# Inverse roots of four layer norms and a rms norm by a power on GpSimd, in a two-layer kernel on one core

## The chip, the cores and the metric

The kernel runs on one core of a Trainium2 chip. The metric is the device time of one execution in microseconds, as the median of several runs. Engines go by the names of the profile: PE is TensorE's matmuls (PEld its weight loads), DVE is VectorE, ACT is ScalarE, POOL is GpSimd, SP is SyncE, which issues most of the DMAs.

## The reference

Two transformer layers on x of [2, 1024, 128], in fp32. Each has six modulation vectors from a conditioning vector (shift, scale and gate, for the attention and for the feed-forward part).

```python
def _layernorm(x, axis=-1, eps=1e-05):
    m = jnp.mean(x, axis=axis, keepdims=True)
    v = jnp.var(x, axis=axis, keepdims=True)
    return (x - m) / jnp.sqrt(v + eps)
...
def rms_norm(x, gamma):
    n = jnp.sqrt(jnp.sum(x * x, axis=-1, keepdims=True))
    return gamma * (x / jnp.maximum(n, 1e-12)) * x.shape[-1] ** 0.5
...
h = _layernorm(x, axis=-1) * (1 + ca) + sa
x = x + ga * _L0_attn_ref(h, ...)      # rms_norm, then linear attention on second-order Taylor features, 8 heads of 16
h = _layernorm(x, axis=-1) * (1 + cb) + sb
x = x + gb * _L0_ffn_ref(h, ...)       # top 2 of 8 experts, gated units with a sigmoid-gelu, weighted sum
...
h = _layernorm(x, axis=-1) * (1 + ca) + sa
x = x + ga * _L1_attn_ref(h, ...)      # 16 heads of 8; only the 34 queries of largest |q|_1 attend, the others give 0
h = _layernorm(x, axis=-1) * (1 + cb) + sb
x = x + gb * _L1_ffn_ref(h, ...)       # top 1 of 8 expert matrices
```

The deviations, `sqrt(v + eps)` and the root in `rms_norm`, are what the change computes in another way.

## The kernel before

Everything stays in SBUF between the two layers. A batch of 1024 tokens is 8 tiles of 128 tokens, held as `x_sb` with tokens on the partitions; products take 512 tokens at a time. For each batch b (0 and 1) the work is cut into stages: **A** layer norm 0, rms norm, projections, Taylor features and their state; **B** linear attention's output, folded output weights, residual; **C** layer norm 1 and the router; **D** sixteen steps (half a batch times an expert) of the first experts (gate and up products at L573, down product at L583, ACT's two activations at L896 and L900); **E** layer norm 2 and layer 1's projections; **F** selection of 34 queries by five rounds of MAX8, FIND_INDEX8 and MATCH_REPLACE8 on DVE (L1334, L1337, L1340); **G** attention of the selected queries, five chunks, each with a masked score row and a softmax on ACT (L931, L936), and the way back to the tokens with wo1 (L705); **H** layer norm 3 and the second router (L719, L538); **I** the second experts (L736 on PE, L1445 on DVE) and their bias (L551).

The four layer norms are one pattern over three engines. DVE's `norm` takes statistics of 8 tiles (L1147), aggregates them (L1152) and adds epsilon (L1154), which gives the variances of a batch as one 128x8 tile in `sd[:, b, 0]`. ACT's `deviations` takes the root (L759) into `sd[:, b, 1]`; DVE waits for it, makes the reciprocal (L1157, `sd[:, b, 2]`) and the shift (L1158, `sd[:, b, 3]`). Then DVE scales four tiles (L1161, `xn`) and ACT the other four (L764, `normalise`); PE transposes `xn` (L387), and ACT applies the modulation (L771). The rms norm of stage A goes alike: PE sums the squares into a PSUM bank (L430, key "ss"), ACT takes the root from there (L800), DVE clamps it (L1172), takes the reciprocal (L1173) and multiplies by the root of 128 (L1174); ACT's `heads` (L811) then scales the projections of L436 by it. ACT loads a table whenever its next function isn't in the loaded one: roots, exponentials and gelus need different ones.

GpSimd sets constants up at the start, then multiplies gates into weights ("folds", L1040 and L1045: layer 0's `wout0g`, `downg`, `dbiasg`, later layer 1's `wo1g`, `bo1g`, `ewg`, `ebg`), clears a tile and adds a bias to the residual of each batch in stage F (L1077).

Each engine runs its instructions in order. That order is planned: the table `TIMES` gives each stage of each batch a start and an end, each step in a stage stands at a fraction of it (`yield 0.05`), and `follow` sorts the steps of ACT, DVE and GpSimd by these times, while `lead` does so for PE and also looks at PSUM banks. So the times in `TIMES` only set orders; engines meet by semaphores (`ln_var`, `ln_sd`, `ln_shift`, `ln_xn`, `rms_ready`, and one for every PSUM bank by `ready` and `freed`).

Of the kernel before, what the change touches and what calls it, by code (L numbers as in the profile page):

```python
# [6 lines left out]
ALU = mybir.AluOpType  # L7
# [6 lines left out]
P = 128  # L14
B, N, D = 2, 1024, 128
TB = N // P
# [41 lines left out]
TIMES = {("A", 0): (9.87, 52.65), ("B", 0): (54.36, 66.95), ("C", 0): (71.1, 85.7), ("D", 0): (84.77, 142.9),  # L58
# [67 lines left out]
def adaln_two_layers(nc, a, out):  # L126
    with ExitStack() as ctx:
# [15 lines left out]
        sd = sb("sd", [P, B, 4, TB])  # L143

# [229 lines left out]
        N_CONST = 4 + 2 + 3 + 3 + 3 * NF + 4  # L374
        FOLD = [B, B * (2 + NQ), B * (4 + NQ), B * (5 + 2 * NQ)]
        DMAS_C, DMAS_MOD, DMAS_W0, DMAS_MOE, DMAS_W1, DMAS_FFN1 = 2, 2, 4, 10, 8, 9
        N_IDENT = 4
# [376 lines left out]
        def _(act):  # L754
            fn = nc.scalar.activation

            def deviations(i, b):
                act.wait_ge(ln_var[i], b + 1)
                fn(sd[:, b, 1, :], sd[:, b, 0, :], ACT.Sqrt).then_inc(ln_sd[i], 1)  # L759

# [23 lines left out]
            def stage_a(b):  # L784
                yield 0.015
                deviations(0, b)
# [12 lines left out]
                ps = ready(act, ("ss", b))  # L799
                freed(fn(rms[:, b, 0, :], ps[:, 0:TB], ACT.Sqrt), ("ss", b))  # L800
# [74 lines left out]
            def stage_c(b):  # L875
                yield 0.05
                deviations(1, b)
                yield 0.09
                normalise(1, b)
                for k in range(NBLK):  # L880
                    yield 0.15 + 0.1 * k
                    modulate(1, b, k)
                yield 0.55
                exponentials(0, b)
                yield 0.96
                turned_weights(0, b)
# [20 lines left out]
            def stage_e(b):  # L907
                yield 0.05
                deviations(2, b)
                yield 0.09  # L910
                normalise(2, b)
                for k in range(NBLK):
                    yield 0.15 + 0.1 * k
                    modulate(2, b, k)
                for k in range(NBLK):
                    yield 0.75 + 0.1 * k
                    ps = ready(act, ("kT", b, k))
                    freed(fn(kT[:, b, k * BLK:(k + 1) * BLK], ps, ACT.Identity, bias=bk1[:, 0:1]), ("kT", b, k))
                yield 0.95
                for k in range(NBLK):  # L920
                    ps = ready(act, ("qnT", b, k))
                    freed(fn(qnT[:, 0, k * BLK:(k + 1) * BLK], ps[0:H1, :], ACT.Copy), ("qnT", b, k))
# [44 lines left out]
            def stage_h(b):  # L967
                yield 0.05
                deviations(3, b)
# [19 lines left out]
        def _(pool):  # L989
# [9 lines left out]
            def setup():  # L999
                const(gp.memset(ones[:, :], 1.0), True)  # L1000
                const(gp.tensor_copy(ones_r[:, :], ones[0:H1, :]))
# [66 lines left out]

            def stage_f(b):
# [11 lines left out]
            plan.follow(dict(B=stage_b, F=stage_f))  # L1081
# [3 lines left out]
        def _(dve):  # L1085
# [58 lines left out]
            def norm(i, b, at, step):  # L1144
# [12 lines left out]
                settle(v.reciprocal(sd[:, b, 2, :], sd[:, b, 1, :]))  # L1157
# [6 lines left out]
            def stage_a(b):  # L1164
# [6 lines left out]
                moved(dve, ("ss", b))  # L1171
                settle(v.tensor_scalar(rms[:, b, 1, :], rms[:, b, 0, :], 1e-12, None, ALU.max))  # L1172
                settle(v.reciprocal(rms[:, b, 2, :], rms[:, b, 1, :]))  # L1173
                v.tensor_scalar(rms[:, b, 3, :], rms[:, b, 2, :], float(D) ** 0.5, None, ALU.mult).then_inc(rms_ready, 1)  # L1174
# [363 lines left out]
```

## Time and profile before

| | before |
|---|---|
| median of 3 runs | 438.16 us (437.99 to 439.6) |
| profiled execution, its own time | 437.4 us |
| its span | 435.7 us |
| mean granted TensorE clock | 0.89 |
| PE busy | 345.2 us (79%) |
| DVE busy | 302.6 us (69%) |
| ACT busy | 195.8 us (45%), 351 instructions |
| POOL busy | 38.4 us (9%), 55 instructions |

The span runs from the first to the last recorded instruction; the execution's own time is 1.7 us longer and is 0.8 us below the median. Shares of busy time are means over stages with different limits, so the timeline of each place has to be read with them. In a timeline row stand the start, the duration, the engine, the line, the operation with what it writes and reads, and in brackets the idle time ahead of it with what ended it; a row with xN merges N like instructions.

### The profile page before, as it was taken

The page shows a single profiled execution, that of the slowest core. Times are in us where ns is not written, and L with a number is a line of the kernel's source. Part 1 is how long each engine was busy: PE and PEld are TensorE (multiplying, and loading weights), DVE is VectorE, ACT ScalarE, POOL GpSimd, SP SyncE. Part 2 cuts the span into 40 slices and gives each one's busy share as a digit, 9 for nine tenths or more (in the row PEclk, how much of TensorE's full clock was granted, in tenths as well). Part 3 has the DMA queues.
Part 4 walks back from the last instruction along what each step waited for, and adds up shares of the span by engine and source line. Part 5 has one row for each costly group of instructions (what it writes and reads, how often), then busy time and mean ns, then how long its engine had stood idle before and what let it go on. Part 6 is the DMA issues. An engine that isn't in the chain of part 4 may idle for free. (4 is left out here: it accounts for less than half of the span.)

```text
span 435.7 us, 6096 instructions
## 1 busy us (share of the span) xinstructions
PE 345.2 (79%) x2112; PEld 220.4 (51%) x2112; DVE 302.6 (69%) x867; ACT 195.8 (45%) x351; POOL 38.4 (9%) x55
## 2 busy tenths in 40 slices
PE   2677648878799999868983999977948799995764
PEld 2645532556556457555542566676625355772321
DVE  1468955475866455864899976676798789864775
ACT  2466433439677344565431269973332264325000
POOL 5000995000000000002000000002000000000000
PEclk9999876988899999956996999987966599998899
DMA  7720000000042210003201110000000000001001
GB/s 197 165 75 3 0 2 0 2 0 2 2 149 99 96 41 9 1 0 124 93 30 49 48 50 0 0 2 0 2 0 0 2 0 1 2 0 49 2 0 49
DMA packets 16238, 14.64 MB, mean 34 GB/s; under 512 B 5264, under 2 KB 13904, under 8 KB 16208
## 3 DMA queue, kind: packets, MB, share of 16 engines
q1 hardware_dynamic: 15344, 13.20, 10.1%
q10 hardware_dynamic: 864, 1.05, 0.8%
q8 instruction: 17, 0.28, 0.3%
q14 instruction: 13, 0.11, 0.1%
HBM read 13.13 MB, written 1.11 MB: 33 GB/s over the span
## 5 line engine op out<-in xcount | busy, mean ns | idle before, releaser
L573 PE MATMUL psum<-hT,gup 128*128 128x512 f32 x128 | 64.8, 631 | 0.0
L583 PEld LDWEIGHTS psum<-downg,act_sb 128*128 128x128 f32 x256 | 33.8, 196 | 25.0 <-DVE act_sb L1300 14.0
L896 ACT ACTIVATE t_sb<-psum,gub 128x512 f32<-128x512 f32 x32 | 22.0, 687 | 50.3 <-PE psum L573 31.3
L583 PE MATMUL psum<-downg,act_sb 128*128 128x128 f32 x256 | 35.0, 281 | 9.7 <-DVE act_sb L1300 9.7
L736 PE MATMUL psum<-ewg,hT 128*128 128x512 f32 x64 | 34.4, 661 | 6.8 <-DVE x_sb L1445 6.8
L1445 DVE SCALAR_TENSOR_TENSOR x_sb<-psum,wpad,x_sb 128x128 f32<-128x128 f32 x128 | 35.0, 343 | 5.3 <-PE psum L736 4.6
L573 PEld LDWEIGHTS psum<-hT,gup 128*128 128x128 f32 x128 | 23.4, 201 | 20.8 <-issue 20.2
L1287 DVE SCALAR_TENSOR_TENSOR t_sb<-t_sb,wb 128x512 f32<-128x512 f32 x32 | 22.8, 713 | 12.9 <-ACT t_sb L896 11.8
L827 ACT ACTIVATE featT<-psum 128x512 f32<-128x512 f32 (+1 forms) x48 | 23.6, 525 | 17.5 <-PE psum L387 17.3
L387 PE MATMUL psum<-ident,feat 128*128 128x128 f32 x160 | 28.1, 317 | 1.8 <-ACT featT L827 1.8
L387 PE MATMUL psum<-ident,xn 128*128 128x128 f32 x64 | 13.0, 355 | 20.1 <-issue 10.2
L1300 DVE TENSOR_TENSOR act_sb<-u_sb,t_sb 128x512 f32<-128x512 f32 x32 | 22.2, 692 | 4.2
L453 PE MATMUL psum<-feat,v 128*32 128x128 f32 x256 | 11.0, 293 | 15.7 <-DVE feat L1188 15.7
L387 PEld LDWEIGHTS psum<-ident,feat 128*128 128x128 f32 x160 | 20.3, 160 | 5.7 <-ACT featT L827 4.4
L900 ACT ACTIVATE u_sb<-psum,gub 128x512 f32<-128x512 f32 x32 | 21.9, 685 | 2.3
L736 PEld LDWEIGHTS psum<-ewg,hT 128*128 128x128 f32 x64 | 11.6, 202 | 21.4 <-DVE x_sb L1445 13.7
L387 PEld LDWEIGHTS psum<-ident,xn 128*128 128x128 f32 x64 | 9.6, 182 | 24.4 <-issue 16.8
L660 PE MATMUL psum<-kT,qsel 128*128 128x512 f32 x40 | 20.8, 646 | 0.9 <-DVE qsel L1370 0.8
L674 PE MATMUL psum<-qv,probT 128*128 128x128 f32 x160 | 21.0, 288 | 0.0
L1188 DVE TENSOR_TENSOR feat<-ext 128x1024 f32<-128x1024 f32 x16 | 20.5, 1280 | 0.0
L674 PEld LDWEIGHTS psum<-qv,probT 128*128 128x128 f32 x160 | 20.0, 203 | 0.8 <-DVE o1lo L1396 0.8
L1186 DVE TENSOR_TENSOR feat<-ext 128x1024 f32<-128x1024 f32 x16 | 19.7, 1233 | 0.0
(190 smaller groups left out, 641.2 us busy)
## 6 DMA issues: line engine op xcount, KB each, us to landing
wb<-w_rows SPq DMA_DIRECT2D x16, 512.0 KB, 3.6
x_sb<-in_L_attn_x_dram SPq DMA_DIRECT2D x2, 512.0 KB, 9.0
gup<-_L_ffn_gate_up_proj_dram SPq DMA_DIRECT2D x1, 1024.0 KB
out_dram<-x_sb SPq DMA_DIRECT2D x4, 256.0 KB, 2.4
featT<-in_L_wmod_dram ACTq DMA_DIRECT2D x2, 384.0 KB, 5.5
downg<-in_L_ffn_down_proj_dram SPq DMA_DIRECT2D x1, 512.0 KB
ewg<-in_L_ffn_expert_W_dram SPq DMA_DIRECT2D x1, 512.0 KB
wqkv<-in_L_attn_w_kv_dram ACTq DMA_DIRECT2D x1, 128.0 KB, 7.2
```

What stands on the lines that cost most here:

```text
L387: last = nc.tensor.transpose(ps[0:rows, i * P:(i + 1) * P], src, ident[:, :])
L573: filled(mm(ps, gup[:, e, c:c + I], hT[:, bcols(b, k)], start=True, stop=True), key)
L583: last = mm(sums[k][:, t * P:(t + 1) * P], act_sb[:, i % 2, t * P:(t + 1) * P], downg[:, b, e, :], start=False, stop=(e == E - 1), skip_gr ...
L660: filled(mm(ps, qsel[:, c, :], kT[:, b, k * BLK:(k + 1) * BLK], start=True, stop=True), ("score", b, c, k))
L674: last = mm(ps[:, 0:D], probT[:, c % 2, t, :], qv[:, b, t, D:2 * D], start=(t == 0), stop=(t == TB - 1))
L736: filled(mm(ps, hT[:, cols(b, u)], ewg[:, b, h * half:(h + 1) * half, :] .rearrange("p e d -> p (e d)"), start=True, stop=True), key)
L827: freed(fn(featT[:, t, c:c + w, :].rearrange("p c w -> p (c w)"), ps[:, 0:w * P], ACT.Copy), ("featT", b, t, n))
L896: freed(fn(t_sb[:, i % 2, :], ready(act, key), ACT.Gelu_apprx_sigmoid, bias=gub[:, 0, e:e + 1]), key)
L900: freed(fn(u_sb[:, i % 2, :], ready(act, key), ACT.Identity, bias=gub1[:, e:e + 1]), key)
L1287: v.scalar_tensor_tensor(out=t, in0=t, scalar=GLU_LIMIT, in1=wb[:, group % WSLOTS, e % 2, :], op0=ALU.min, op1=ALU.mult).then_inc(moe_tw, 1)
L1300: v.tensor_tensor(act_sb[:, i % 2, :], u, t, ALU.mult).then_inc(moe_act, 1)
L1445: ins = v.scalar_tensor_tensor(out=x, in0=ps[:, i * D:(i + 1) * D], scalar=wpad[:, b, u, h * half + i:h * half + i + 1], in1=x, op0=ALU.mu ...
```

## The change

- A 128x8 tile `inv_root` of -0.5 is set at the start by GpSimd.
- ACT's `deviations` (eight roots) and its two rms roots go, and with them the eight reciprocals of the layer norms, and the clamp, reciprocal and scaling of the rms norms on DVE.
- GpSimd gets ten `tensor_tensor` operations of 128x8 with `ALU.pow`: eight read the variance and write the inverse deviation, two do the rms norm. For the rms norm DVE first takes the sums out of PSUM with one operation (clamp at 1e-24, times 1/128).
- `TIMES` is replaced as a whole, so that the order of all engines changes.

```diff
-TIMES = {("A", 0): (9.87, 52.65), ("B", 0): (54.36, 66.95), ("C", 0): (71.1, 85.7), ("D", 0): (84.77, 142.9),
...
+TIMES = {("A", 0): (8.81, 16.72), ("B", 0): (50.56, 67.38), ("C", 0): (73.62, 88.22), ("D", 0): (84.28, 141.68),
...
+        inv_root = sb("inv_root", [P, TB])
...
-            def deviations(i, b):
-                act.wait_ge(ln_var[i], b + 1)
-                fn(sd[:, b, 1, :], sd[:, b, 0, :], ACT.Sqrt).then_inc(ln_sd[i], 1)
...
                 yield 0.21
-                ps = ready(act, ("ss", b))
-                freed(fn(rms[:, b, 0, :], ps[:, 0:TB], ACT.Sqrt), ("ss", b))
                 yield 0.23
...
+                const(gp.memset(inv_root[:, :], -0.5), True)
...
+            def deviations(i, b):
+                pool.wait_ge(ln_var[i], b + 1)
+                gp.tensor_tensor(sd[:, b, 2, :], sd[:, b, 0, :], inv_root[:, :], ALU.pow).then_inc(ln_sd[i], 1)
+
+            def stage_a(b):
+                yield 0.015
+                deviations(0, b)
+                yield 0.215
+                moved(pool, ("ss", b))
+                gp.tensor_tensor(rms[:, b, 3, :], rms[:, b, 0, :], inv_root[:, :], ALU.pow).then_inc(rms_ready, 1)
+
+            def stage_c(b):
+                yield 0.05
+                deviations(1, b)
...
-            plan.follow(dict(B=stage_b, F=stage_f))
+            plan.follow(dict(A=stage_a, B=stage_b, C=stage_c, E=stage_e, F=stage_f, H=stage_h))
...
                 dve.wait_ge(ln_sd[i], b + 1)
-                settle(v.reciprocal(sd[:, b, 2, :], sd[:, b, 1, :]))
...
-                moved(dve, ("ss", b))
-                settle(v.tensor_scalar(rms[:, b, 1, :], rms[:, b, 0, :], 1e-12, None, ALU.max))
-                settle(v.reciprocal(rms[:, b, 2, :], rms[:, b, 1, :]))
-                v.tensor_scalar(rms[:, b, 3, :], rms[:, b, 2, :], float(D) ** 0.5, None, ALU.mult).then_inc(rms_ready, 1)
+                ps = ready(dve, ("ss", b))
+                freed(v.tensor_scalar(rms[:, b, 0, :], ps[:, 0:TB], 1e-24, 1.0 / D, ALU.max, ALU.mult), ("ss", b))
```

The stages H and E get a `deviations` on GpSimd like C. Line numbers of the changed kernel stand up to 12 lines off from those of before.

Three places of the new order. First GpSimd, from layer 0's last fold to layer 1's folds (`wo1g`, `bo1g`, `ewg`, `ebg` are layer 1's; `sd` and `rms` are the powers). Before:

```order
L1045 TENSOR_TENSOR dbiasg<-dbias,gate 8x128 x4
L1040 TENSOR_TENSOR wo1g<-wo,gate 128x128
L1040 TENSOR_TENSOR bo1g<-bo,gate 128x128
L1040 TENSOR_TENSOR wo1g<-wo,gate 128x128
L1040 TENSOR_TENSOR bo1g<-bo,gate 128x128
L1040 TENSOR_TENSOR ewg<-ewg,gate 128x1024
```

Now:

```order
L1033 TENSOR_TENSOR dbiasg<-dbias,gate 8x128 x4
L1059 TENSOR_TENSOR sd<-sd,inv_root 128x8
L1066 TENSOR_TENSOR rms<-rms,inv_root 128x8
L1059 TENSOR_TENSOR sd<-sd,inv_root 128x8
L1028 TENSOR_TENSOR wo1g<-wo,gate 128x128
L1028 TENSOR_TENSOR bo1g<-bo,gate 128x128
L1028 TENSOR_TENSOR wo1g<-wo,gate 128x128
L1028 TENSOR_TENSOR bo1g<-bo,gate 128x128
L1028 TENSOR_TENSOR ewg<-ewg,gate 128x1024
```

Three powers (layer norm 0 and the rms norm of batch 1, layer norm 1 of batch 0) now stand between the folds of the two layers, and layer 1's folds wait with them.

Second VectorE at layer norm 1 of batch 1 (stage C) and layer norm 2 of batch 0 (stage E), which follow each other after the first experts of batch 0. Before:

```order
L1147 BN_STATS stats<-x_sb 128x6 x8
L1152 BN_AGGR mv<-stats 128x2 x8
L1154 TENSOR_SCALAR sd<-mv 128x8
L1157 RECIPROCAL sd<-sd 128x8
L1158 SCALAR_TENSOR_TENSOR sd<-mv,sd 128x8
L1161 TENSOR_SCALAR xn<-x_sb,mv,sd 128x128 x4
L1207 TENSOR_TENSOR x_sb<-x_sb,psum 128x512
L1147 BN_STATS stats<-x_sb 128x6 x8
L1152 BN_AGGR mv<-stats 128x2 x8
L1154 TENSOR_SCALAR sd<-mv 128x8
L1238 TENSOR_TENSOR lg<-psum,rb 128x64
L1242 TENSOR_REDUCE lred<-lg 128x8
```

Now:

```order
L1158 BN_STATS stats<-x_sb 128x6 x8
L1163 BN_AGGR mv<-stats 128x2 x8
L1165 TENSOR_SCALAR sd<-mv 128x8
L1215 TENSOR_TENSOR x_sb<-x_sb,psum 128x512
L1158 BN_STATS stats<-x_sb 128x6 x8
L1168 SCALAR_TENSOR_TENSOR sd<-mv,sd 128x8
L1171 TENSOR_SCALAR xn<-x_sb,mv,sd 128x128 x4
L1163 BN_AGGR mv<-stats 128x2 x8
L1165 TENSOR_SCALAR sd<-mv 128x8
L1168 SCALAR_TENSOR_TENSOR sd<-mv,sd 128x8
L1171 TENSOR_SCALAR xn<-x_sb,mv,sd 128x128 x4
L1246 TENSOR_TENSOR lg<-psum,rb 128x64
```

The residual and the statistics of stage E stand between the first norm's variance and its shift, and stage E's shift and `xn` stand ahead of the router's `lg`, where before they stood behind its third operation.

Third TensorE in the tail, from the end of the way back of batch 1's attention to the second router's logits. Before:

```order
L696 MATMUL psum<-onehot,o1hi 128x512
L697 MATMUL psum<-onehot,o1lo 128x512
L705 MATMUL psum<-wo1g,yT 128x128 x8
L551 MATMUL psum<-ebg,wT 128x512 x2
L387 MATMUL psum<-ident,xn 128x128 x8
L719 MATMUL psum<-hT,w1 64x512 x2
L538 MATMUL psum<-w2,yT 128x8 x8
```

Now:

```order
L697 MATMUL psum<-onehot,o1hi 128x512
L698 MATMUL psum<-onehot,o1lo 128x512
L737 MATMUL psum<-ewg,hT 128x512 x2
L706 MATMUL psum<-wo1g,yT 128x128 x8
L737 MATMUL psum<-ewg,hT 128x512 x2
L388 MATMUL psum<-ident,xn 128x128 x8
L720 MATMUL psum<-hT,w1 64x512 x2
L552 MATMUL psum<-ebg,wT 128x512 x2
L539 MATMUL psum<-w2,yT 128x8 x8
```

Two groups of batch 0's experts (L737) came in, ahead of and behind the output product (L706), and the bias product of batch 0 (L552) moved between the two products of the router.

Elsewhere, by the same orders: on DVE the rms sums of batch 1 are read (L1182) between the two residuals of stage B; layer norm 2 of batch 1 has a softmax chunk's five operations (L1396 to L1404) between L1165 and L1168; at layer norm 3 of batch 0 a MAX8 and a FIND_INDEX8 stand there, and one round of the selection more lies ahead of it; at layer norm 3 of batch 1 eight accumulations (L1453). On PE one step of batch 1's first experts moved ahead of G's first chunk. On ACT the table loads go from 20 to 12.

## Rows read from the trace of the kernel before

**Rows 1.** The page's first part: busy time and share of each engine.
```profile
PE 345.2 (79%) x2112; PEld 220.4 (51%) x2112; DVE 302.6 (69%) x867; ACT 195.8 (45%) x351; POOL 38.4 (9%) x55
```

**Rows 2.** Groups by line and shape, ACT (busy us, mean ns | idle before).
```profile
L759 ACT ACTIVATE sd<-sd 128x8 f32<-128x8 f32 x8 | 1.7, 208 | 21.2 <-DVE sd L1154 21.2
```

**Rows 3.** Timeline, layer norm 0 of batch 0 (start us, us, engine, line).
```profile
12.29 0.17 DVE L1154 TENSOR_SCALAR sd<-mv 128x8 f32<-128x8 f32 x1
12.49 0.21 ACT L759 ACTIVATE sd<-sd 128x8 f32<-128x8 f32 x1 [3.84 <-DVE sd L1154]
...
12.97 0.17 DVE L1158 SCALAR_TENSOR_TENSOR sd<-mv,sd 128x8 f32<-128x8 f32 x1
```

**Rows 4.** Timeline of ACT, layer norm 1 of batch 1.
```profile
180.89 1.28 ACT L759 ACT_TABLE_LOAD   x1
184.63 0.21 ACT L759 ACTIVATE sd<-sd 128x8 f32<-128x8 f32 x1 [2.45 <-DVE sd L1154]
```

**Rows 5.** Groups by line, POOL, two shapes of folds.
```profile
L1040 POOL TENSOR_TENSOR ewg<-ewg,gate 128x1024 f32<-128x1024 f32 x2 | 4.7, 2340 | 0.2
...
L1040 POOL TENSOR_TENSOR wo1g<-wo,gate 128x128 f32<-128x128 f32 x2 | 0.9, 456 | 0.2
```

**Rows 6.** Timeline, rms norm of batch 0, root and first reader.
```profile
22.00 0.18 ACT L800 ACTIVATE rms<-psum 128x8 f32<-128x8 f32 x1 [3.73 <-PE psum L430]
...
23.55 0.47 ACT L811 ACTIVATE ext<-psum,rms 128x256 f32<-128x256 f32 x1 [1.37 <-PE psum L436]
```

**Rows 7.** Timeline of DVE, end of stage A and layer norm 0 of batch 1.
```profile
62.94 2.67 DVE L1201 COPY state<-state 32x64 f32<-32x64 f32 x4 [4.06 <-ACT state L841]
...
68.00 1.44 DVE L1154 TENSOR_SCALAR sd<-mv 128x8 f32<-128x8 f32 x1
```

**Rows 8.** Timeline of DVE, the state copies of batch 1.
```profile
134.03 0.79 DVE L1201 COPY state<-state 32x64 f32<-32x64 f32 x4 [2.43 <-ACT state L841]
```

**Rows 9.** Timeline of PE, what waits for the state copies of batch 0.
```profile
65.71 1.09 PE L387 MATMUL psum<-ident,state 128*128 128x128 f32 x4 [3.55 <-DVE state L1201]
```

**Rows 10.** Timeline of POOL, layer 1's second long fold.
```profile
67.06 2.34 POOL L1040 TENSOR_TENSOR ewg<-ewg,gate 128x1024 f32<-128x1024 f32 x1
```

**Rows 11.** Timeline of DVE, between layer norm 1 of batch 1 and the router.
```profile
186.21 0.68 DVE L1207 TENSOR_TENSOR x_sb<-x_sb,psum 128x512 f32<-128x512 f32 x1
187.00 1.65 DVE L1147 BATCH_NORM_STATS2 stats<-x_sb 128x6 f32<-128x128 f32 x8
...
193.79 1.11 DVE L1161 TENSOR_SCALAR xn<-x_sb,mv,sd 128x128 f32<-128x128 f32 x4
```

**Rows 12.** Timeline of ACT, one softmax chunk of batch 0 in stage G.
```profile
264.88 1.17 ACT L931 ACTIVATE srow<-iota_key,farcol 128x1024 f32<-128x1024 f32 x1
266.06 1.28 ACT L936 ACT_TABLE_LOAD   x1
...
272.02 1.17 ACT L931 ACTIVATE srow<-iota_key,farcol 128x1024 f32<-128x1024 f32 x1
```

**Rows 13.** The page's fifth part, the two products of the first experts.
```profile
L573 PE MATMUL psum<-hT,gup 128*128 128x512 f32 x128 | 64.8, 631 | 0.0
...
L583 PE MATMUL psum<-downg,act_sb 128*128 128x128 f32 x256 | 35.0, 281 | 9.7 <-DVE act_sb L1300 9.7
```

**Rows 14.** Timeline of DVE, two rounds of the selection of batch 1.
```profile
323.38 1.22 DVE L1334 MAX8 sel<-qnT 16x8 f32<-16x1024 f32 x1
...
327.13 1.22 DVE L1334 MAX8 sel<-qnT 16x8 f32<-16x1024 f32 x1
```

**Rows 15.** Timeline of PE in the tail, experts, bias, transposes, second router.
```profile
382.44 1.88 PE L736 MATMUL psum<-ewg,hT 128*128 128x512 f32 x4
...
390.65 1.88 PE L551 MATMUL psum<-ebg,wT 128*128 128x512 f32 x4
395.97 1.26 PE L387 MATMUL psum<-ident,xn 128*128 128x128 f32 x8 [3.43 <-issue]
...
401.88 1.92 PE L538 MATMUL psum<-w,yT 64*128 64x8 f32 x16 [0.82 <-ACT yT L978]
```

More of the change, by code:

```diff
@@ L373, in adaln_two_layers @@
         GATES_AT = 2
-        N_CONST = 4 + 2 + 3 + 3 + 3 * NF + 4
+        N_CONST = 1 + 4 + 2 + 3 + 3 + 3 * NF + 4
         FOLD = [B, B * (2 + NQ), B * (4 + NQ), B * (5 + 2 * NQ)]
         DMAS_C, DMAS_MOD, DMAS_W0, DMAS_MOE, DMAS_W1, DMAS_FFN1 = 2, 2, 4, 10, 8, 9
-        N_IDENT = 4
+        N_IDENT = 5
         @block.tensor
@@ L784, in stage_a @@
             def stage_a(b):
-                yield 0.015
-                deviations(0, b)
                 yield 0.04
@@ L875, in stage_c @@
             def stage_c(b):
-                yield 0.05
-                deviations(1, b)
                 yield 0.09
@@ L907, in stage_e @@
             def stage_e(b):
-                yield 0.05
-                deviations(2, b)
                 yield 0.09
@@ L967, in stage_h @@
             def stage_h(b):
-                yield 0.05
-                deviations(3, b)
                 yield 0.09
@@ L1067, in stage_b, with stage_e, stage_h @@
                     fold_bias(1, b, ebg, eb)
+            def deviations(i, b):
[10 more added lines that the diff above has]
+                deviations(1, b)
+            def stage_e(b):
+                yield 0.05
+                deviations(2, b)
+            def stage_h(b):
+                yield 0.05
+                deviations(3, b)
             def stage_f(b):
```

8 rows, old and new, of the table TIMES are left out of this document.

## The prediction

> **What bounds the kernel now.** I read the page's first part for shares, the groups by line for prices, then the timeline at each of the ten places that the change touches. No engine is full: TensorE is busy for 79% of the span and VectorE for 69%, while ScalarE has 45% and GpSimd 9% [rows 1]. So the time is the sum of stretches with different limits, and what counts is which wait ends last in each. What the change takes away is small: eight roots of 208 ns [rows 2] with their table loads, eight short reciprocals, and the like twice for the rms norm. What matters is whether these stood on a path, and what GpSimd's power costs in their place.
>
> At the first layer norm the hand-over can be read in full [rows 3]: L1154 ends at 12.46, ACT's root starts at 12.49, and L1158 starts at 12.97. Root, reciprocal and hand-overs make 0.51 us. The root needs a table that the gelus and exponentials of the kernel push out, but its load is made long before: in C1 from 180.89 to 182.17, and then ACT is idle for 2.45 us until L1154 lets the root start [rows 4]. All four loads on the root's line lie like that, and so do two Exp loads that follow a root. Six loads of 1.28 us, 7.7 us of ACT time, so buy nothing by themselves.
>
> **The price of the power, d.** No row shows it. GpSimd's products of 128 and of 1024 elements in a lane take 456 and 2340 ns [rows 5], so 2.1 ns for an element and about 0.19 us for none: if a power cost a product, 8 elements would take 0.2 us. That is the lower end. The upper end is the longest product of these, 2.34 us. I take 1.0 us, twice the 456 ns row, the nearest in size, because a power is more work for an element than a product.
>
> **The change part by part** (the sum is made against the profiled execution's 437.4 us).
>
> 1. *Layer norms on the path.* With d in place of root and reciprocal, and 0.1 us for hand-overs (0.03 from VectorE to ACT [rows 3], twice and a little more), a norm costs d + 0.1 - 0.51, about d - 0.4. Two of the eight have nothing between L1165 and L1168 while other engines wait: layer norm 0 of batch 0 and layer norm 1 of batch 0, each +0.6 (between -0.2 and +1.9). Layer norm 0 of batch 1 has the same order, but the attention of batch 0 runs beside it; nothing. The other five are covered by VectorE work that now stands between (the next batch's statistics at C1, the scaling of a softmax chunk at E1, a MAX8 and a FIND_INDEX8 at H0, eight accumulations at H1) or, at E0, by the router of batch 1. Without that cover each would cost the same 0.6.
> 2. *The rms norm.* Root, clamp, reciprocal and scale become one VectorE operation and the power. In batch 0 the sums are ready at 22.00, and the first reader starts only at 23.55, since it waits for L436 on TensorE [rows 6]. New end: 22.00 + 0.17 + 0.1 + d, so nothing up to d = 1.25. Batch 1's first reader waits for L436 in the same way. Zero; at the upper end +1.1 each.
> 3. *Layer 1's folds leave the stretch from 60 to 71 us.* On GpSimd there, they ran beside the state copies, which took 2.67 us [rows 7] and not the 0.79 us of the other batch [rows 8]; TensorE stood idle for 3.55 us and went on when the copies ended [rows 9]. GpSimd works in order, and the folds now stand behind the power of layer norm 1 of batch 0. So -1.9.
> 4. *They come back about 97 us.* There they lie beside VectorE's feature products of batch 1. What that costs, the old place tells: L1154 took 1.44 us [rows 7] instead of 0.17 [rows 3], ending with the fold that began at 67.06 [rows 10]. With the copies that was 3.2 us of delay. So 0 to 3.2, and I take 1.5, about half, since VectorE waits for ACT in part of A1 as well and a delay in such a wait costs nothing.
> 5. *C1 and E0.* VectorE now puts the residual and E0's eight statistics between C1's L1165 and L1168. Before, they came behind it and took from 186.21 to 188.65 [rows 11]; L1168 stood 0.68 us behind the start of L1154, as in [rows 3], and now comes some 1.9 us later, with the power covered. Against it, E0's scaling and its four xn (1.11 us) no longer stand inside the router's chain, where they were at 193.5 to 194.9 [rows 11]: -1.4. Net +0.5, between 0 and +1.9.
> 6. *D1 and G0.* One step of the experts of batch 1 moves ahead of the first softmax chunk. The chunks are bound by ACT, from 264.88 to 272.02, 7.14 us, with two table loads in each [rows 12]. One chunk loses a pair of loads (2.6 us) and a pair of activations of its experts (about 1.3): at most -3.8. The step runs by itself on TensorE instead, 64.8 / 32 + 35.0 / 32 = 3.1 us [rows 13]. Net -0.7, between -2 and +1.5. These are the other two of eight loads.
> 7. *H0, G1 and the tail.* One round of the selection of batch 1 (3.75 us from one MAX8 to the next [rows 14]) is done before layer norm 3 of batch 0, so the selected queries may come some 3.7 us earlier. But experts of batch 0 that filled TensorE until then move to the tail: one group of 1.88 us ahead of the output product L705, one behind it, and the bias product L551 between the two router products. The group behind fills part of an idle 3.43 us and costs nothing; the first costs 1.9, the bias 1.9 less the 0.8 that the second router product waited anyway [rows 15]. Net -3.7 + 1.9 + 1.1 = -0.7, between -2.5 and +0.5.
>
> Sum: 0.6 + 0.6 + 0 - 1.9 + 1.5 + 0.5 - 0.7 - 0.7 = -0.1. The profiled execution lies 0.8 us below the median of the runs, 438.16, so the median should be about 438.0: no change that can be told, as about 0.5%, 2.2 us, is what a measurement of this kernel tells from none.
>
> **A rule weighed.** In G0 the activation L931 ends at 266.05, the table load starts at 266.06, and the next chunk follows with no other gap behind it [rows 12]: a switch costs the load's 1.28 us. The Trainium skill (ScalarE: Activation LUTs, What ACT_TABLE_LOAD costs) puts a whole switch at 2.66 us, of which some 1.38 us is a drain; as an estimate from that page, eight switches would be 21 us. The trace does not agree: no drain shows beside these loads.
>
> **The rivals.**
> - *GpSimd's power is slow.* Slower. It decides from d = 1.25, where the rms norms lose their cover. At d = 2.34 us two layer norms cost 1.3 each over the forecast and the two rms norms 1.1 each: +4.8, so 442.8; at 3.2 us it would be 446. For it: no row shows a power, and the engine's few products are long ones. Against it: only 8 elements in a lane. Chance 0.18.
> - *The folds collide in A1.* GpSimd's folds and VectorE's products shut each other out, and the full 3.2 us is paid; C1 pays its full 1.9 too. Then 1.7 + 1.4 = +3.1, so 441.1. For it: L1154 ended with the fold beside it [rows 7, 10]. Against it: VectorE has waits in A1 that could take the delay. Chance 0.12. The Trainium skill (SBUF — State Buffer, SBUF: two separate sides) states that the port pair which the two engines share is an exclusive lock, with the loser blocked for a whole instruction; the 1.44 us of L1154 agree.
> - *The freed ACT and the earlier selection carry to the end.* If the groups and the bias in the tail find room, the 3.7 us of point 7 stay (-3.0 to the forecast), and the chunk of point 6 gains its 2 (-1.3): 433.7. For it: TensorE has an idle 3.43 us in the tail [rows 15]. Against it: the norm there waits for the residual, and that for the output product behind the first group. Chance 0.27.
> - *All eight table loads stood on the path after all.* 8 x 1.28 = 10.3 us, so 428. ACT's idle time behind the load [rows 4] speaks against it. Chance 0.06.
> - *The change doesn't do what it says*: roots and loads go, but their place was never waited for, and the new order of the engines leaves the time where it was. Chance 0.04, counted as no change.
>
> **How the numbers follow.** Forecast 0.33, with the last rival 0.37 for no change; faster 0.27 + 0.06 = 0.33; slower 0.18 + 0.12 = 0.30. The predicted time is the forecast's, 438.0. The range runs from 432 (the third rival, and a little more where the first chunk and the copies give their most) to 445 (the first rival up to d = 2.9): it leaves out the loads on the path and a slower power, together under 0.15. As both signs hold most of the chance, the likeliest case's own range stands here: 435.8 to 440.2.
>
> **What would show it.** Right: a power near 1 us; L1168 about 0.6 us later behind its L1165 at the first layer norm; state copies near 0.8 us; layer 1's folds from about 97 us on; twelve table loads. Wrong: a power above 1.25 us with ACT's first ext waiting for GpSimd; feature products in A1 that end with the folds and delay TensorE; the scores of G1 some 3 us earlier and a tail that is no longer.

## The result: slower by 1.6%, and the profile after

The changed kernel takes 444.75 us in the median of 10 runs (441.89 to 450.81), against 437.7 us (436.42 to 439.6) of ten runs of the kernel before: a ratio of 1.0157, with a 95% interval of 1.0131 to 1.0183, so 6.9 us more. The ratio leaves out two runs of the changed kernel in a slower state (450.5 and 450.8). The forecast was no change at 438.0 us, most likely between 435.8 and 440.2; the time lies at the upper end of the wide range (432 to 445), and a loss was forecast as the least likely direction. All ratios below are to the kernel before on the chip of that run; a difference in us is the ratio less one, times 438.

The groups by line of the changed kernel (busy us, mean ns | idle before) give the price that no row of before had, GpSimd's power:

```profile
L1059 POOL TENSOR_TENSOR sd<-sd,inv_root 128x8 f32<-128x8 f32 x8 | 13.1, 1640 | 273.6 <-DVE sd L1165 273.6
L1066 POOL TENSOR_TENSOR rms<-rms,inv_root 128x8 f32<-128x8 f32 x2 | 3.3, 1638 | 26.8 <-DVE rms L1182 26.8
L887 ACT ACT_TABLE_LOAD x5 | 6.4, 1283 | 1.4 <-PE psum L574 1.4
L925 ACT ACT_TABLE_LOAD x4 | 5.1, 1283 | 0.1
L862 ACT ACT_TABLE_LOAD x2 | 2.6, 1283 | 0.0
L779 ACT ACT_TABLE_LOAD x1 | 1.3, 1283 | 4.2 <-issue 4.2
```

A power takes 1.64 us, every time. The table loads are 12, as the order said. The timeline of the changed kernel at layer norm 0 of batch 0 and at its rms norm (start us, us, engine, line):

```profile
11.98 0.17 DVE L1165 TENSOR_SCALAR sd<-mv 128x8 f32<-128x8 f32 x1
12.24 1.65 POOL L1059 TENSOR_TENSOR sd<-sd,inv_root 128x8 f32<-128x8 f32 x1 [4.86 <-DVE sd L1165]
13.92 0.17 DVE L1168 SCALAR_TENSOR_TENSOR sd<-mv,sd 128x8 f32<-128x8 f32 x1 [1.76 <-POOL sd L1059]
...
22.94 0.17 DVE L1182 TENSOR_SCALAR rms<-psum 128x8 f32<-128x8 f32 x1 [6.22 <-PE psum L431]
23.18 1.64 POOL L1066 TENSOR_TENSOR rms<-rms,inv_root 128x8 f32<-128x8 f32 x1 [9.30 <-DVE rms L1182]
24.86 0.47 ACT L804 ACTIVATE ext<-psum,rms 128x256 f32<-128x256 f32 x1 [5.64 <-POOL rms L1066]
```

From the end of the variance (12.15) to the shift (13.92) it is 1.77 us, where 0.51 stood in [rows 3]: +1.26. At the rms norm ACT's first reader now waits for GpSimd and no longer for TensorE, as [rows 6] had it: the power has lost its cover there. Then VectorE's timeline of the changed kernel, first at the state copies, then in stage A of batch 1, and GpSimd's long fold beside the latter:

```profile
65.14 0.78 DVE L1209 COPY state<-state 32x64 f32<-32x64 f32 x4 [3.62 <-ACT state L834]
...
101.81 3.37 DVE L1194 TENSOR_TENSOR feat<-ext 128x1024 f32<-128x1024 f32 x1
105.10 1.47 DVE L1196 TENSOR_TENSOR feat<-ext 128x1024 f32<-128x1024 f32 x1
...
106.95 1.21 DVE L1194 TENSOR_TENSOR feat<-ext 128x1024 f32<-128x1024 f32 x1
```

```profile
101.68 2.42 POOL L1028 TENSOR_TENSOR ewg<-ewg,gate 128x1024 f32<-128x1024 f32 x1
```

The copies fell from 2.67 us [rows 7] to 0.78. One feature product took 3.37 us instead of 1.21: it began after the fold at 101.68, and ended one product's time after the fold did, at 104.10.

Last, TensorE's first product of the first experts, for batch 0 and for batch 1. Before:

```profile
121.34 1.02 PE L573 MATMUL psum<-hT,gup 128*128 128x512 f32 x2
...
199.12 1.92 PE L573 MATMUL psum<-hT,gup 128*128 128x512 f32 x2
```

After:

```profile
126.41 1.02 PE L574 MATMUL psum<-hT,gup 128*128 128x512 f32 x2
...
206.22 1.91 PE L574 MATMUL psum<-hT,gup 128*128 128x512 f32 x2
```

So of the 7.5 us by which these two spans differ (443.2 and 435.7), 5.1 are there when batch 0's experts begin and 7.1 when batch 1's begin. The second half of the program adds 0.4. Not all of the 5.1 need be the change's. From TensorE's first group of feature products to its second one it is 3.05 us before and 4.38 after:

```profile
26.93 0.64 PE L453 MATMUL psum<-feat,v 128*32 128x128 f32 x16 [2.20 <-DVE feat L1188]
...
29.98 0.64 PE L453 MATMUL psum<-feat,v 128*32 128x128 f32 x16
```

```profile
28.24 1.08 PE L454 MATMUL psum<-feat,v 128*32 128x128 f32 x16 [2.57 <-DVE feat L1196]
...
32.62 0.65 PE L454 MATMUL psum<-feat,v 128*32 128x128 f32 x16
```

These 1.3 us come and go between profiles of the same instructions, as the last section shows.

### The profile page after: what moved, and what is told of

The parts are those of the page before. It is cut to its first block and busy times, and to the rows that moved or that the text cites. A ratio compares the mean times of both kernels' runs of the same rounds, so it can differ in the third digit from the quotient of the medians.

```text
span 443.2 us, 6077 instructions
## 1 busy us (share of the span) xinstructions
PE 346.6 (78%) x2112; PEld 222.0 (50%) x2112; DVE 298.6 (67%) x855; ACT 183.9 (41%) x333; POOL 58.6 (13%) x66
## 5 line engine op out<-in xcount | busy, mean ns | idle before, releaser
L1059 POOL TENSOR_TENSOR sd<-sd,inv_root 128x8 f32<-128x8 f32 x8 | 13.1, 1640 | 273.6 <-DVE sd L1165 273.6
L1453 DVE SCALAR_TENSOR_TENSOR x_sb<-psum,wpad,x_sb 128x128 f32<-128x128 f32 x128 | 35.1, 344 | 12.8 <-PE psum L737 12.4
L737 PE MATMUL psum<-ewg,hT 128*128 128x512 f32 x64 | 36.1, 689 | 5.7 <-DVE x_sb L1453 5.7
L388 PE MATMUL psum<-ident,xn 128*128 128x128 f32 x64 | 14.7, 399 | 27.4 <-issue 13.0
L388 PE MATMUL psum<-ident,feat 128*128 128x128 f32 x160 | 29.7, 333 | 1.3 <-ACT featT L820 1.3
L761 ACT ACTIVATE xn<-x_sb,sd 128x128 f32<-128x128 f32 x32 | 13.1, 482 | 34.2 <-DVE sd L1168 34.2
L388 PEld LDWEIGHTS psum<-ident,xn 128*128 128x128 f32 x64 | 11.6, 210 | 31.1 <-issue 18.4
L388 PEld LDWEIGHTS psum<-ident,feat 128*128 128x128 f32 x160 | 21.7, 168 | 5.3 <-ACT featT L820 4.0
L737 PEld LDWEIGHTS psum<-ewg,hT 128*128 128x128 f32 x64 | 12.4, 215 | 22.2 <-DVE x_sb L1453 13.6
L1194 DVE TENSOR_TENSOR feat<-ext 128x1024 f32<-128x1024 f32 x16 | 21.9, 1368 | 0.0
L1196 DVE TENSOR_TENSOR feat<-ext 128x1024 f32<-128x1024 f32 x16 | 21.0, 1313 | 0.0
L454 PEld LDWEIGHTS psum<-feat,v 128*32 128x32 f32 x256 | 6.7, 118 | 27.3 <-DVE feat L1196 24.3
```

Of the source, the lines that this page charges most:

```text
L388: last = nc.tensor.transpose(ps[0:rows, i * P:(i + 1) * P], src, ident[:, :])
L737: filled(mm(ps, hT[:, cols(b, u)], ewg[:, b, h * half:(h + 1) * half, :] .rearrange("p e d -> p (e d)"), start=True, stop=True), key)
L1194: v.tensor_tensor(f[:, 0:HALF // 2], own[:, 0:HALF // 2], rolled[:, 0:HALF // 2], ALU.mult)
L1196: v.tensor_tensor(f[:, HALF // 2:HALF], own[:, HALF // 2:], rolled[:, HALF // 2:], ALU.mult)\
L1453: ins = v.scalar_tensor_tensor(out=x, in0=ps[:, i * D:(i + 1) * D], scalar=wpad[:, b, u, h * half + i:h * half + i + 1], in1=x, op0=ALU.mu ...
```

## The experiments

Three theories after this profile: **P**, the power's duration is paid at the norms that nothing covers; **F**, layer 1's folds in their new place; **O**, the new order by itself.

### Order, power and duration apart

e1 puts the new table into the kernel before. e2 keeps the old table in the changed kernel. e3 leaves the changed kernel as it is, but for one word in two places: a product stands where the power was, so the inverse roots are left out.

```diff
# e1: before.py with TIMES of the change      # e2: the change with TIMES of before
# e3:
-gp.tensor_tensor(sd[:, b, 2, :], sd[:, b, 0, :], inv_root[:, :], ALU.pow)
+gp.tensor_tensor(sd[:, b, 2, :], sd[:, b, 0, :], inv_root[:, :], ALU.mult)
...
```

> The new table of times with the roots and reciprocals left on ACT and VectorE, so no power and the folds of layer 1 in their old place. Theory P (the power's 1.64 us stands on the path at several norms: layer norm 0, rms norm and layer norm 1 of batch 0, layer norm 3 of batch 1, about 5.3 us by the waits in the changed trace): 437 to 439.5 us. Theory F (layer 1's folds beside batch 1's feature products are most of the loss): also 437 to 439.5. Theory O (the new order itself loses, by the experts moved into the tail): 442 or more.

> The power on GpSimd with the old table of times; the folds of layer 1 still stand behind the power of layer norm 1 of batch 0, since GpSimd's new steps are sorted in front of them. Theory P: no less than 443, rather more, because fewer norms have work between variance and shift. Theory F: 442 to 445. Theory O: 438 to 440.

> The changed kernel with a product in place of each of the ten powers: the inverse roots are not computed, everything else runs in the same order. By the fold rows a product of 128x8 takes about 0.2 us. Theory P: four norms on the path give back 1.4 us each, so 439 to 440. Theory F or O: 443 or more, since neither the folds nor the order change.

Measured: e1 1.0074 (1.0038 to 1.0109), +3.2 us; e2 1.0171 (1.0117 to 1.0225), +7.5 us; e3 1.0017 (0.9986 to 1.0048), +0.7 us. So the power's duration beyond a product's is worth 1.0157 - 1.0017, 6.1 us, and P holds; e2, e5 and f2, which do compute the roots, lose by the power too, so e3's other values are not needed to explain it. But e1 came out between the values of P and O: the new order costs 3.2 us with the roots on ACT and with the folds in their old place. Against roots on ACT, the power costs 7.5 us in the old order (5.1 to 9.9) and 3.6 in the new: the new order hides about half of it, at a price. e3 against e1 also tells what the ten roots, the reciprocals and six more table loads of e1 (18 for 12) cost together: 0.57%, 2.5 us (0.4 to 4.5), where the loads alone are 7.7 us of ACT time. (The folds stand elsewhere in e1, which in the medians of the next experiments is worth nothing that can be told.)

e5 makes each power twice, those of the rms norms too, so that each is ready 1.64 us later.

```diff
+gp.tensor_tensor(sd[:, b, 1, :], sd[:, b, 0, :], inv_root[:, :], ALU.pow)
 gp.tensor_tensor(sd[:, b, 2, :], sd[:, b, 0, :], inv_root[:, :], ALU.pow).then_inc(ln_sd[i], 1)
...
```

> The changed kernel with each power made twice, the first time into a row that nobody reads; order otherwise the same. It lengthens each wait by another 1.64 us. The product in place of the power took 6.3 us off for 1.4 us less of duration. Theory P (the end moves with the power's duration, some four norms in a row): 451 to 453. If the sixth microsecond of the product run came from something other than the duration (values, the clock): 446 to 449.

Measured: 1.0488 (1.0429 to 1.0547), +21.4 us. That is 14.5 us above the changed kernel, twice what was expected: at 3.3 us the power is also longer than the work that covers it in the late norms. At layer norm 1 of batch 1 and at both layer norms 3, VectorE does not wait for GpSimd in the changed kernel, and in e5 it waits for 1.08, 0.93 and 1.28 us. The price does not rise in a line with the duration, but with each cover that it outlasts.

### The folds

e4 puts layer 1's folds back behind layer 0's. e11 and e12 move the folds of `ewg` and `ebg` behind the bias addition of stage F, in the kernel before and in the changed one.

```diff
# e4, GpSimd's stage_b
                         fold_bias(0, b, dbiasg, dbias)
+                else:
                     return
                 pool.wait_ge(w1_in, 16 * DMAS_W1)
# e11, e12, GpSimd's stage_f
                                  ALU.add).then_inc(bo_added, 1)
+                if b == 0:
+                    pool.wait_ge(ffn1_in, 16 * DMAS_FFN1)
+                    for g in range(B):
+                        fold(1, 1, g, ewg[:, g], ewg[:, B - 1])
+                        fold_bias(1, g, ebg, eb)
```

> The changed kernel with layer 1's folds put back directly behind layer 0's folds on GpSimd, ahead of the power of layer norm 0 of batch 1. Theory P: the feature products of batch 1 give back about 3.8 us and the state copies take 1.9 again, so about 443. Theory F: 440 or less. Theory O: as P or above.

> The kernel before with the folds of ewg and ebg moved on GpSimd behind the bias addition of batch 0 (stage F), beside the selection and batch 1's experts; nothing else moves. If what they cost at 60 to 71 us lies on the path (the copies of the state took 2.67 us for 0.79): 1.9 us less, about 436. If the folds cost as much in the new place: as before, within 1 us.

> The changed kernel with the same folds moved behind the bias addition of batch 0. If their place beside the feature products of batch 1 costs what the milestones say (3.7 us between layer norm 1 of batch 0 and the first expert product, of which the run with early folds gave back 2.4): 441 to 442.5. If the loss is the power's alone: 444 or more.

Measured: e4 1.0163 (1.0092 to 1.0235), no different from the change's 1.0157; e11 0.9987 (0.9953 to 1.0022), no different from the kernel before; e12 1.025 (1.0214 to 1.0286), 4.1 us worse than the change. So the medians give F nothing, but e4's interval leaves 3 us to either side. The traces show that the folds hold VectorE up in all three places. Beside the feature products they cost more than the row above: the fifteen products from 97 us on take 16.5 us in the changed kernel and 13.6 in e4 and e12, 2.9 more, where the state copies win 1.9. TensorE's first expert product of batch 0 in e4, then in e12, against 126.41:

```profile
123.99 1.02 PE L574 MATMUL psum<-hT,gup 128*128 128x512 f32 x2
```

```profile
123.03 1.02 PE L574 MATMUL psum<-hT,gup 128*128 128x512 f32 x2
```

The changed kernel, e7, e10 and f2 run the same instructions until there, and begin between 125.6 and 126.4. Both e4 and e12 are still as far ahead when batch 1's experts begin, but no median shows a gain at the end. In e12 the folds now hold up batch 1's experts, where two of VectorE's operations take 2.7 us and not 0.69; for e4 it stays open whether the gain lasts, and as e6 and e8 lie 2.9 us apart at the same place (last section), a single profile is a hint and no proof.

### Which powers are paid

e9 has the product at both layer norms 0, both rms norms and layer norm 1 of batch 0, e10 at the other five norms. They leave the inverse roots out where they have the product. f2 takes the cover away in the changed kernel: layer norms 1 to 3 have nothing between variance and shift.

```diff
# e9 (e10 with pow and mult exchanged, and the rms norms left)
+op = ALU.mult if (i, b) in {(0, 0), (0, 1), (1, 0)} else ALU.pow
-gp.tensor_tensor(sd[:, b, 2, :], sd[:, b, 0, :], inv_root[:, :], ALU.pow)
+gp.tensor_tensor(sd[:, b, 2, :], sd[:, b, 0, :], inv_root[:, :], op)
...
-gp.tensor_tensor(rms[:, b, 3, :], rms[:, b, 0, :], inv_root[:, :], ALU.pow)
+gp.tensor_tensor(rms[:, b, 3, :], rms[:, b, 0, :], inv_root[:, :], ALU.mult)
# f2 (and f1, the same in e1's kernel), VectorE, for norms 1, 2 and 3
-                yield from norm(1, b, 0.02, 0.06)
+                yield from norm(1, b, 0.02, 0.0001)
```

> The changed kernel with a product in place of the power at layer norm 0 of both batches, both rms norms and layer norm 1 of batch 0 (no inverse root there), the power at the other five norms. Order and folds as in the changed kernel. If the power's price is paid in stage A and carried from there to the end: the 4.8 us by which the product run was ahead of the changed kernel at the first expert product, so 440. If slack further on takes up what stage A wins: 443 or more.

> The other half: the power in stage A and at layer norm 1 of batch 0, a product at layer norm 1 of batch 1 and at layer norms 2 and 3 of both batches. The two halves should add up to the 6.3 us of the run with ten products. If stage A pays: 442.5 to 444. If the late norms pay: 440 or less.

> The changed kernel with the same edit, so that the shift follows the power at once, and the power lies open at all eight norms: 0.1 + 1.64 us from variance to shift. If the cover hides the power as the prediction said: 444.75 plus 1.2 at each of C1, H0 and H1, about 448. If work between variance and shift costs the chain as much as the bare power: 443.5 to 445.5, no change.

Measured: e9 1.0077 (1.0046 to 1.0108), 3.5 us less than the change; e10 1.0165 (1.0115 to 1.0214), nothing less; f2 1.0233 (1.0189 to 1.0277), 3.3 us more. So the early five are paid, as a group, and the late five are covered (to within 2.5 us, by the two intervals); without its cover three of them cost what the expectation said. VectorE's timeline of f2 at the last norm shows the bare power, 0.1 us more than its 1.64:

```profile
400.00 0.17 DVE L1165 TENSOR_SCALAR sd<-mv 128x8 f32<-128x8 f32 x1
401.92 0.17 DVE L1168 SCALAR_TENSOR_TENSOR sd<-mv,sd 128x8 f32<-128x8 f32 x1 [1.75 <-POOL sd L1059]
```

e9 and e10 together give 3.2 us where ten products gave 6.1; their intervals are wide enough for the difference, and it stays open whether there is more in it.

### Where the new order loses

f1 is e1 without work between variance and shift. e7 moves the last experts of batch 0 out of the changed kernel's tail again, so that TensorE's order at the end is that of before.

```diff
# e7
-         ("I", 0): (213.81, 249.94), ...
+         ("I", 0): (216.0, 241.0), ...
...
-                yield 0.98
+                yield 0.98 if b else 1.1
                 for u in range(TB):
                     moved(dve, ("ffn", b, u, 1))
```

> The new order with the roots on ACT, and on VectorE nothing between a norm's variance and its shift: the work put there (a residual and statistics at C1, a softmax chunk's scaling at E1, MAX8 and FIND_INDEX8 at H0, eight accumulations at H1) follows the four xn instead. The run of the new order with roots on ACT lies 0.74% above the kernel before. If it is the inserted work that the chain waits for (by the changed trace 2.26 us from variance to shift at C1, 1.99 at H1, 2.37 at H0, against 0.51): 1.5 to 3.5 us back, 437.5 to 439.5. If the new order loses by something else: 440 or more.

> The changed kernel with the last experts of batch 0 back ahead of the way back of batch 1's attention: in the tail no expert group stands around the output product, the bias product follows it as before, and nothing stands between variance and shift of layer norm 3 of batch 1. The changed trace loses 7.3 us from the end of the last values to the end, and wins 3.8 in the attention of batch 1 before. Theory O' (the tail's order costs more than the groups' time, by the accumulations in the norm and by TensorE's clock after the idle time): the end of the values moves by +3.8 and the tail gives back 5 or more, so 442 to 443.5. If the groups only change places: 444.5 as before, within 1 us.

Measured: f1 1.0061 (1.0028 to 1.0093), not told apart from e1; e7 1.0208 (1.0146 to 1.0271), no faster than the change. So the tail's order is not where the loss lies, and taking the inserted work away on VectorE alone is no help (why, the table below tells). g1 and g2 are the kernel before with a table cut in two, and no power; the first half is the rows of stages A and B of both batches and of C and D of batch 0.

> The kernel before with the roots on ACT, with the old times for stages A and B of both batches and C and D of batch 0, and the new times for all stages after. The whole new table lost 0.74% with the roots on ACT. In its trace the first expert product of batch 1 came 2.5 us late, of which 1.15 in D0 and 1.1 in C1. If the new first half loses: 437 to 439 us. If the second half loses: 440 or more.

> The reverse: the new times for stages A and B of both batches and C and D of batch 0, the old ones after, roots on ACT. If the new first half loses: 439.5 to 441.5. If the second half does: 437 to 439.

Measured: g1, old first half and new second half, 0.9965 (0.9923 to 1.0006), -1.5 us; g2, the reverse, 1.0105 (1.0046 to 1.0164), +4.6 us. The loss is in the first half, and no cost of the new second half is to be seen. The cut is not clean, though: where C of batch 1 and E of batch 0 meet, g1 and g2 have orders that neither kernel has. TensorE's first product of batch 0's experts, the last down products of these and the first product of batch 1's experts, in e1, then in g1:

```profile
121.53 1.02 PE L573 MATMUL psum<-hT,gup 128*128 128x512 f32 x2
...
183.57 1.16 PE L583 MATMUL psum<-downg,act_sb 128*128 128x128 f32 x8 [0.28 <-DVE act_sb L1300]
...
201.58 1.92 PE L573 MATMUL psum<-hT,gup 128*128 128x512 f32 x2
```

```profile
121.11 1.45 PE L569 MATMUL psum<-hT,gup 128*128 128x512 f32 x3
...
181.99 1.16 PE L579 MATMUL psum<-downg,act_sb 128*128 128x128 f32 x8 [0.28 <-DVE act_sb L1296]
...
198.03 1.92 PE L569 MATMUL psum<-hT,gup 128*128 128x512 f32 x2
```

They end 3.6 us apart. The same rows of five kernels, in us:

| | first experts of batch 0 start at | to their last down products (D0) | from there to batch 1's experts (C1, E0) |
|---|---|---|---|
| before | 121.34 | 60.88 | 16.90 |
| g1, old first half | 121.11 | 60.88 | 16.04 |
| e1, new order | 121.53 | 62.04 | 18.01 |
| g2, new first half | 121.90 | 62.03 | 18.67 |
| the change | 126.41 | 62.04 | 17.77 |

D0 is 1.16 us longer wherever the first half is new. One place is to be seen in TensorE's timeline of e1 there: the output product of batch 1's attention came one expert step earlier than before, and waits for ACT.

```profile
166.90 0.60 PE L387 MATMUL psum<-ident,at 128*128 128x128 f32 x4
168.19 1.16 PE L511 MATMUL psum<-wout0g,atT 128*128 128x128 f32 x8 [0.69 <-ACT atT L865]
```

Before, the same product had no wait. Its 0.7 us are part of the 1.16. At C1 it is the inserted work. VectorE's variance and shift of layer norm 1 of batch 1 in e1, then in g1, which has nothing between them:

```profile
185.78 0.17 DVE L1154 TENSOR_SCALAR sd<-mv 128x8 f32<-128x8 f32 x1
...
188.43 0.17 DVE L1158 SCALAR_TENSOR_TENSOR sd<-mv,sd 128x8 f32<-128x8 f32 x1
```

```profile
184.20 0.17 DVE L1150 TENSOR_SCALAR sd<-mv 128x8 f32<-128x8 f32 x1
...
184.88 0.17 DVE L1154 SCALAR_TENSOR_TENSOR sd<-mv,sd 128x8 f32<-128x8 f32 x1
```

From the end of the one to the start of the other it is 2.48 us against 0.51, 1.97 more, which is what e1 loses to g1 in the last column. Against the kernel before, e1 loses 1.1 there, and not 1.97, since E0's scaling no longer stands inside the router's chain (g1, which has that alone, wins 0.9). f1 has the shift after 0.51 us too, but ACT's new order puts the root of layer norm 2 between the two modulations of layer norm 1, and TensorE waits for the second one: f1 has 17.34 us in that column. In g2 the router's exponential stands behind E0's scaling and a table load on ACT, so part of g2's 4.6 us comes from an order that the changed kernel does not have.

### Versions that the runs pointed to

e6 has ACT's roots where the power is paid and the power elsewhere, e8 is e6 with e7's tail, g3 has ACT's roots and the old times in the first half, and the power with the new times in the second.

```diff
# e6, e8, g3: ACT's deviations, VectorE's reciprocal and the old rms norm come back, under
+        ON_ACT = {(0, 0), (0, 1), (1, 0)}
...
+                if (i, b) in ON_ACT:
+                    settle(v.reciprocal(sd[:, b, 2, :], sd[:, b, 1, :]))
```

> The new order with ACT's root and VectorE's reciprocal for stage A of both batches, the rms norms and layer norm 1 of batch 0, where the root's table stays loaded from the start; the power stays at the other five. The folds of layer 1 go back to their old place with that. Theory P with its share of 4.8 us in stage A: 439.5 to 441. If the loss sits in the later stages (C1, E, H): 443 or more.

> Both edits of the two runs before together. If the two gains stand by themselves: their sum, 437.5 to 439, about the kernel before. If the tail's edit is neutral: as the run with roots on ACT early.

> The version that the runs point to: the old times in the first half with the roots of stage A, the rms norms and layer norm 1 of batch 0 on ACT, and the power with the new times in the second half, where its cover holds, so that no table for the root is loaded after stage A. If the cover holds and the first half is where the new order loses: 436 to 438, the kernel before or a little less. If the second half loses: 440 or more.

Measured: e6 1.0148 (1.0087 to 1.0209), e8 1.0058 (0.9981 to 1.0136), g3 1.003 (0.9985 to 1.0075). None is faster than the kernel before. e6 missed its value by 5 us, and e8 came out 3.9 us below it; the last section comes back to that. In g3 the cover was not there, as the old first half puts nothing between the variance and the shift of layer norm 1 of batch 1:

```profile
186.59 0.17 DVE L1176 SCALAR_TENSOR_TENSOR sd<-mv,sd 128x8 f32<-128x8 f32 x1 [1.82 <-POOL sd L1072]
```

From the last down products to batch 1's experts g3 takes 18.13 us, 2.1 more than g1, so it is no clean test of a covered power. Of the kernels with new times, g1, which has no power at all, is the only one whose middle is below the kernel before, and its interval takes in no change.

### The power by size

f3 runs powers of five sizes and two products on GpSimd at the start.

```diff
+            for w in (1, 4, 8, 16, 32):
+                gp.tensor_tensor(trial[:, 2, 0:w], trial[:, 0, 0:w], trial[:, 1, 0:w], ALU.pow).then_inc(trial_set, 1)
+                pool.wait_ge(trial_set, trial_count())
+            for w in (8, 32):
...
```

> The changed kernel with seven more GpSimd operations after its constants: the power of 128x1, x4, x8, x16 and x32, then a product of 128x8 and x32. The time of the kernel means nothing here. The power of 128x8 took 1.64 us. If it costs by the element, with the 0.19 us of a product for none: 0.18 us for each, so 0.4, 0.9, 1.6, 3.1 and 6.0 us. If it is a fixed call: about 1.6 us for all. Product: 0.2 to 0.3 us.

Groups by line and shape of that run, GpSimd:

```profile
L1105 POOL TENSOR_TENSOR trial<-trial 128x32 f32<-128x32 f32 x1 | 5.4, 5429 | 0.1
L1105 POOL TENSOR_TENSOR trial<-trial 128x16 f32<-128x16 f32 x1 | 2.9, 2901 | 0.1
L1105 POOL TENSOR_TENSOR trial<-trial 128x8 f32<-128x8 f32 x1 | 1.6, 1637 | 0.1
L1105 POOL TENSOR_TENSOR trial<-trial 128x4 f32<-128x4 f32 x1 | 1.0, 1021 | 0.1
L1105 POOL TENSOR_TENSOR trial<-trial 128x1 f32<-128x1 f32 x1 | 0.6, 557 | 0.1
L1108 POOL TENSOR_TENSOR trial<-trial 128x32 f32<-128x32 f32 x1 | 0.3, 252 | 0.1
L1108 POOL TENSOR_TENSOR trial<-trial 128x8 f32<-128x8 f32 x1 | 0.2, 206 | 0.1
```

From 1 to 32 elements in a lane the power rises by (5429 - 557) / 31, 157 ns for each, on about 0.4 us. A product rises by 2 ns for each on 0.19 us.

## Why the prediction was wrong, point by point

- **The price of the power** was bounded rightly (0.2 to 2.34 us) and taken too low: 1.0 for 1.64. "Twice the nearest row" looked at the duration of a product, in which 2 ns are for an element; a power has 157 ns for one. The rival of a slow power came in part, between its deciding point of 1.25 us and its 2.34: by its own formulas 1.64 us is 2.1 us over the forecast, which alone would be 440.1.
- **Point 1**: the formula d - 0.4 gives 1.24, and the first norm shows 1.26. Mis-sized by d alone: two norms, 2.5 instead of 1.2. That the late norms are covered held (e10 within 2.5 us, f2).
- **Point 2**: zero was taken, but 1.64 is beyond 1.25: 0.4 at each rms norm. Points 1 and 2 together become 3.3 us by their own formulas, against roots on ACT. Against e9's products of 0.2 us the same formulas give 3.7, and e9 measured 3.5 (1.7 to 5.3 by the two intervals).
- **Points 3 and 4**: -1.9 was seen in the copies, but the feature products lose 2.9 (one of them 2.2), where 1.5 was taken: the rows give about +1.0 for a sum of -0.4. At the end neither can be told from nothing by e4 and e11. Of the rival of colliding folds the collision is there in full; that it decides the time is not shown. By the Trainium skill (SBUF — State Buffer, SBUF: two separate sides) the shared port pair is an exclusive lock for a whole instruction; the product that took 3.37 us and ended 1.08 us after the fold agrees.
- **Points 5 to 7** and what they left out: this step failed most. They made the new order worth -0.9 us; e1 measured +3.2 with no power in it. Points 6 and 7 lie in the second half, which g1 shows to be as cheap as they said (-1.5, between -3.4 and +0.3, for -1.4). As 0.9 of g1's gain arises at C1, that they fit is in part luck. What is missing lies in the first half: point 5 priced C1 and E0 at +0.5, and the rows of e1 show +1.1 (of the changed kernel +0.9); stages B and D, where the table also moved steps, were not priced at all, as if an order that I had not read cost nothing, and D0 shows +1.16. In g2 the whole first half costs 4.6 us (2.0 to 7.2).
- Sum: new order with the roots on ACT 3.2 (e1), early powers 3.3 by points 1 and 2 at 1.64 us, folds and late powers nothing that the medians tell: 6.5 of the 6.9 us measured. The close fit is not a proof of each part, as the intervals are 1.5 to 2 us wide to either side.
- **The rule weighed** stays as the trace had it. Eight loads left, and e3 against e1 puts six of them, with all roots and reciprocals, at 2.5 us (at most 4.5), less than the 7.7 us that the loads last by their rows. The Trainium skill's 2.66 us for a switch (ScalarE: Activation LUTs, What ACT_TABLE_LOAD costs) would make them 16 us by an estimate, and no run here shows that. The rival in which all eight loads were paid is out.

## What to carry to other kernels

Ask of a replaced operation not only how long it takes, but which covers it outlasts: the same power cost nothing that could be told at five norms and 1.3 us at two, and made twice it broke through the covers too. When a change brings a new order of all engines, run the old code in the new order first: that one kernel would have shown half of the loss. And a power on GpSimd is paid by the element, so it suits tiles of a few elements in a lane whose result nobody waits for.

## What the runs showed of the hardware

- GpSimd's power costs 0.4 us and 157 ns for each element in a lane, some 80 times a product's 1.9 ns (46 ns more for 24 elements more).
- Two profiles of the same code can differ. e6 and e8 run the same instructions in the same order up to about 360 us, where the second experts of batch 0 differ. TensorE's timeline of e6, then e8, at the first features:

```profile
26.81 1.08 PE L455 MATMUL psum<-feat,v 128*32 128x128 f32 x16 [2.20 <-DVE feat L1210]
```

```profile
26.81 0.65 PE L455 MATMUL psum<-feat,v 128*32 128x128 f32 x16 [2.20 <-DVE feat L1210]
```

  They start at the same moment, and one takes 1.7 times as long, while the granted clock stands at 1.00 in both from 27 to 32 us; what makes the difference stays open. The first experts of batch 0 then start at 123.41 in e6 and at 120.56 in e8. Later, the busy times by stretch (PE, PEld, DVE, ACT and POOL with their instructions, TensorE's granted clock, the DMA share and GB/s), first e6, then e8, show a granted clock of 0.89 in e6, so some 1.2 GHz in between, and 2.4 GHz all through in e8. As e6 is behind by then, the two stretches do not hold quite the same work:

```profile
246.00:262.00 16.00, 15.43 (x112) 10.12 (x114) 12.15 (x26) 6.19 (x9) 0.00 (x0) 0.89 0.18 66
```

```profile
246.00:262.00 16.00, 15.67 (x120) 10.01 (x121) 12.86 (x29) 7.48 (x9) 0.00 (x0) 1.00 0.09 34
```

  So 3 us between two profiles need not be the code's, and for differences under 1% the medians over many executions decide; where four were made, the intervals above are up to 0.8% wide to either side.
